# Keys and values of the first context pair, projected ahead of the last tile's turns and down product

## The chip, the core and the metric

The kernel runs on one core of one Trainium2 chip. The metric is device time in microseconds (us). Engines are called PE (TensorE, the matmul engine), ACT (ScalarE), DVE (VectorE), POOL (GpSimd) and SP (SyncE, which issues the large transfers). Each engine runs its own instructions in order, and waits on semaphores for the others.

## The reference

One decoder layer on 16 x 64 = 1024 tokens of width 512, in float32, with three parts, each followed by a residual sum and a layer norm:

```python
s = silu(x @ w_gate.T)                  # 1376 hidden columns
s[the half of each row smallest in |s|] = 0
x = layernorm(x + (s * (x @ w_up.T)) @ w_down.T)

q, k, v = (proj(z, W, b) for z in (x, ctx, ctx))   # 16 heads x 8 x 4 components m
q, k, v = (z + 0.1 * amp * einsum('bhsdi,hij->bhsdj', z, interference) for z in (q, k, v))
w = softmax(einsum('bhqdm,bhkdm->bhqkm', q, k) / sqrt(8), over keys)
x = layernorm(x + einsum('bhqkm,bhkdm->bhqdm', w, v) @ Wo.T + bo)

probs = softmax(x @ W_router.T); w = its two largest, normalised
lora = einsum('ter,eor,te->to', einsum('td,erd->ter', x, lora_A), lora_B, w) * 2
x = layernorm(x + x @ W_base.T + b_base + lora)
```

k and v depend on `ctx_4096` and weights alone, q on the first part's output.

## The kernel before

The tokens are NT = 8 tiles of 128 rows. Each factor of a large product is kept as a high and a low float32r part, and a product is three matmuls (`mm3`).

*Weights.* A weight is loaded in panels, each into a slot of SBUF (`slot_no`), and turned by PE in units of four matmuls into a PSUM bank (`turn_units`, `bank_of`). ACT copies the high part to the weight's home (`units_hi`), DVE writes the low part (`units_lo`); then the bank is free. Units of Wk, Wv and Wq multiply by `blk`, which folds the interference in ("folding units"); those of Wo, the adapters and W_base transpose. `REST` holds these 23 units.

*First part.* For each tile PE runs gate and up products. ACT applies silu and counts signs at four guesses of a threshold (`count`). DVE multiplies (`product`) and finds the exact threshold (`search_count`, `search_first`, `search_second`, `search_pick`). PE sums a flag (`flag_sum`), DVE reads it and masks the products (`apply_mask`, semaphore `masked`); a slow bisection runs only if the flag is set. Then PE turns the masked products (`h_turn_down`), ACT and DVE split them (`h_evac`, `h_lo`), and PE runs the down product of 33 matmuls into bank M0 (`down_mm`). While DVE searches tile t+1, PE runs the down product of tile t and the gate and up products of tile t+1. After the last tile's up product there is no further tile.

*Last tile.* Before the last mask PE turns six units (Wk and half of Wv). The last tile's turned products go through banks M1, M0, M1 in turn, each waiting for the one before. Beside each of the first 11 pairs of the down product stands one unit. Then `FIRST_PAIR` follows: q, k and v of the first two tiles with the context's turns and the last six units between them. W_base and the adapters share slots with earlier weights, and the loads of Wq, the context, Wo and the rest wait for the slots' units and for the last mask.

*Attention.* For each of 8 tiles there are 8 turns (`scores`, `row_max`, `less_max`, `exps`, `prob_turn`, `pT_evac`, `weighted_v`, `normalise`), and the projections of the next pair and the third part stand between them. POOL copies keys into `kx` (`keys_out`), ACT queries into `qx` (`queries_out`).

*Order.* The order is written out by hand, engine by engine. `phase(...)` lays several uses over one region of SBUF, so a buffer's home decides from when it may be written.

Of the kernel before, what the change touches and what calls it, by code (L numbers as in the profile page):

```python
# [5 lines left out]
P = 128  # L6
# [32 lines left out]
def decoder_kernel(nc, x, ctx_in, w_gate, w_up, w_down, wq, bq, wk, bk, wv, bv, interference, amp, wo, bo,  # L39
# [23 lines left out]
    with ExitStack() as stack:  # L63
# [81 lines left out]
        V3 = A0 + 2 * I - 4 * D - VX  # L145
        with ExitStack() as attention_phase:
            wc, s_c0, rows_f, c_d0, c_d1, c_h, vx3_f, s_c1, c_m1, c_p1, c_c, c_y = phase(attention_phase, "attn", [
                ("weights", W0, WC, F32R), ("s0", WC, 4 * D, F32), ("rows", WC + 4 * D, 3 * D, F32),
                ("d0", D0, IC * D, F32), ("d1", D1, IC * D, F32), ("pair", H0, 4 * D, F32R), ("vx3", V3, VX, F32),
                ("s1", V3 + VX, 4 * D, F32), ("m1", A1, I, F32), ("p1", A1 + I, I, F32), ("first", C0, 4 * D, F32R),  # L150
                ("y", Y0, D, F32)])
# [18 lines left out]
        pairT2 = chunked(split_pair(c_h, 0, 2 * D), KC)  # L170
        firstT2 = chunked(split_pair(c_c, 0, 2 * D), KC)
# [19 lines left out]
        kb, qb = (c_d1[:, n * 2 * D:(n + 1) * 2 * D].rearrange("p (c t) -> p c t", c=KC) for n in range(2))  # L191
        pT = [c_d1[:, (4 + n) * D:(5 + n) * D] for n in range(2)]
        yb = c_d1[:, 6 * D:8 * D].rearrange("p (a n) -> p a n", a=2)
        bo_f, bb_f, attn_f = (rows_f[:, n * D:(n + 1) * D] for n in range(3))
        attn_n = attn_f.rearrange("p (b f) -> p b f", b=BT)
# [3 lines left out]
        sub = [s_c1[:, n * D:(n + 1) * D] for n in range(2)]  # L199
        pr = [s_c1[:, (2 + n) * D:(3 + n) * D] for n in range(2)]  # L200
        x2 = c_y[:, :]
        vx_flat = [c_d0[:, 4096:4096 + VX], c_p1[:, 0:VX], c_d1[:, 8 * D:8 * D + VX], vx3_f[:, :]]
# [33 lines left out]
        def turned_bank(t, g):  # L236

            return (M1, M0, M1)[g] if t == NT - 1 else ps[:, g, :]
# [13 lines left out]
            x2_done xb1_done xb2_done k_mm kb_done kx_done q_mm qb_done qx_done v_mm vx_done x2T_mm x2T_done  # L252
# [5 lines left out]
        stage_sem = [sem(f"stage{i}") for i in range(9)]  # L258
# [7 lines left out]
        slots = [s_d0[:, :], s_d1[:, :], s_d2[:, :], s_d3[:, :], s_a1[:, :], x_slot, s_h[:, :], s_c0[:, :], s_c1[:, :]]  # L266
        SLOTS = len(slots)
        slot_no = [0, 1, 2, 3, 4, 5, 6, 4, 5, 7, 8, 7, 8, 7, 8]
# [60 lines left out]
        square_panel(w_base, wb2, "plain")  # L329
# [3 lines left out]
        for oc in range(KC):  # L333
# [8 lines left out]
             (lbT[:, :],), P, D)])  # L342

# [4 lines left out]
        for n, (_, units) in enumerate(panels):  # L348
            for unit in units:
# [12 lines left out]
        R0, R1 = 6, 6 + IC  # L362

        FIRST_PAIR = ("q_0", "unit", "ctx_a", "unit", "q_1", "unit", "ctx_b", "unit", "k_0", "unit", "k_1", "unit",
                      "v_a", "v_b")
        assert len(REST) == R1 + FIRST_PAIR.count("unit")

        def bank_of(u):
            if u in GATE_UP or u in DOWN:
                return (3, 4, 5, 7)[u % 4]  # L370
            return (u - REST[0]) % 6
# [38 lines left out]
        def _(sp):  # L410
            def load_ctx(k):
                if k >= 2:
                    sp.wait_ge(sm["cT_mm"], k - 1)
                sp.dma_start(cnat[k % 2], cf[k * P:(k + 1) * P, :]).then_inc(sm[f"ctx_loaded{k % 2}"], 16)

            sp.dma_start(xs[:, 0, :], xf[0:P, :]).then_inc(sm["x_first"], 16)
            for n, (loads, _) in enumerate(panels):
# [5 lines left out]
                if n == 10:  # L423
                    sp.wait_ge(sm["hT_mm"], 3 * (NT - 1))
# [13 lines left out]
                if n == 10:  # L438
                    for b, d in ((bo, bo_f), (b_base, bb_f)):
                        sp.dma_start(d, b.rearrange("(a n) -> a n", a=1).to_broadcast([P, D])).then_inc(sm["bias_rows"], 16)  # L440

            for k in range(2, 4):
                load_ctx(k)
            for u in range(NT + 2):
# [13 lines left out]
        def _(pool):  # L458
# [65 lines left out]
            for t in range(NT):  # L524
                thresholds(t)
                if t >= 1:
                    rstd_("v1_done", "r1_done", t - 1)

            pool.wait_ge(sm["down_mm"], NT)
            step_(nc.gpsimd.memset(kx, 0.0))  # L530
            rstd_("v1_done", "r1_done", NT - 1)
            pool.wait_ge(sm["r1_done"], NT)
            pool.wait_ge(sm["x1_done"], NT)

# [7 lines left out]

            for j in range(VXN - 1):
                vx_zeros(j)
# [13 lines left out]

            pool.wait_ge(sm["bias_rows"], 32)
            pool.wait_ge(sm["unit_mm"], NUNITS)  # L560
            vx_zeros(VXN - 1)
            keys_out(0, 0)
# [43 lines left out]
        def _(pe):  # L606
# [65 lines left out]
            def up_part(t, n):  # L672
                cols = slice(n * 512, min(I, n * 512 + 512))
                for c in range(KC):
                    ins = mm3(up_ps[:, cols], [v[:, c, :] for v in xT2[t % 2]], [v[:, c, cols] for v in wu2],
# [18 lines left out]
            def h_turn_down(t, beside=()):  # L694
# [1089 lines left out]
```

## Time and profile before

| | us |
|---|---|
| median of 3 runs (585.46 to 587.46) | 586.92 |
| the profiled execution | 587.33 |
| its span, first to last instruction | 585.6 |
| PE busy | 538.2 (92%) |
| DVE busy | 388.6 (66%) |
| ACT busy | 266.5 (46%) |
| POOL busy | 115.3 (20%) |

The mean granted TensorE clock is 0.977 of full speed. The profile's strip cuts the span into 40 slices of 14.64 us; a digit is the busy share, or the granted clock, in tenths (9 is 90% or more):

```profile
PE   5999799999999998688999999999999999999974
PEclk9999899999999999689999999999999999999987
```

Times in the rows count from the first instruction. "Idle before" and the engine behind the arrow name what an instruction waited for. Matmuls overlap, so the distance from start to start is what one costs, not its length.

### The profile page before, as it was taken

Reading aid. Unit: us, or ns where it says so; the run is one execution under the profiler, and the core shown is the slowest. Engines: PE = TensorE matmul, PEld = TensorE weight load, DVE = VectorE, ACT = ScalarE, POOL = GpSimd, SP = SyncE. Lnnn points to the kernel's source line nnn. Section 1 sums busy time; section 2 is a strip of 40 time slices with the busy share of each in tenths; the row PEclk is TensorE's granted clock in tenths of the full one; section 3 lists DMA queues with packets and bytes.
Section 4 is the critical chain, followed back from the end, with each engine's and each line's share of the span. In section 5 each row is a group of like instructions: output and inputs, shape, how many; then the busy total and the mean of one; then the engine's idle time right before and its main releaser. Section 6 shows DMA issues by size and latency. Waiting matters only on the chain.

```text
span 585.6 us, 8992 instructions
## 1 busy us (share of the span) xinstructions
PE 538.2 (92%) x3184; PEld 462.2 (79%) x3184; DVE 388.6 (66%) x938; ACT 266.5 (46%) x493; POOL 115.3 (20%) x288
## 2 busy tenths in 40 slices
PE   5999799999999998688999999999999999999974
PEld 4888688888888887578778897888978889778752
DVE  3569666676757768643565667865678656878654
ACT  3486425336263453243525465335644455555431
POOL 6020102203022120004211030210312102232041
PEclk9999899999999999689999999999999999999987
DMA  8741000000000006062100001000000000000000
GB/s 254 252 146 61 13 0 2 0 1 2 0 2 0 1 25 227 27 183 46 36 1 1 1 1 37 19 2 18 2 2 19 0 19 2 2 19 4 15 1 36
DMA packets 15311, 21.65 MB, mean 37 GB/s; under 512 B 4953, under 2 KB 5465, under 8 KB 15265
## 3 DMA queue, kind: packets, MB, share of 16 engines
q1 hardware_dynamic: 15104, 21.06, 11.1%
q8 instruction: 25, 0.41, 0.3%
q0 software_dynamic: 160, 0.01, 0.2%
q14 instruction: 22, 0.17, 0.1%
HBM read 18.96 MB, written 2.10 MB: 36 GB/s over the span
## 4 chain that ended last, share of the span: by engine, by line
PE 74%; DVE 14%; ACT 4%; issue 3%; DMA 3%; POOL 1%; DVEq 0%; SPq 0%; POOLq 0%; ACTq 0%
PE ps L629 13%; PE ps L631 12%; PE ps L630 12%; PE ps L890 7%; PE ps L866 6%; PE ps L643 4%; PE ps L876 4%; PE ps L721 3%; PE ps L729 3%; PE ps L722 3%; DVE smax L1507 2%; DVE attn_s L1516 2%; DMA setup_d<-in_L_attn_w_gate 2%; PE ps L710 1%; PE ps L838 1%
## 5 line engine op out<-in xcount | busy, mean ns | idle before, releaser
L1140 ACT ACTIVATE attn_s<-attn_s 128x512 f32<-128x512 f32 x64 | 40.2, 629 | 74.0 <-DVE attn_s L1516 73.8
L629 PE MATMUL ps<-ffn_w,ffn_x 128*128 128x512 f32 (+1 forms) x192 | 73.0, 380 | 0.2 <-DVE ffn_wd L405 0.2
L631 PE MATMUL ps<-ffn_w,ffn_x 128*128 128x512 f32 (+1 forms) x192 | 71.3, 371 | 0.0
L630 PE MATMUL ps<-ffn_w,ffn_x 128*128 128x512 f32 (+1 forms) x192 | 71.2, 371 | 0.0
L866 PE MATMUL ps<-attn_d 128*128 128x256 f32 x256 | 66.8, 383 | 0.4 <-POOL attn_d L554 0.4
L1507 DVE TENSOR_REDUCE smax<-ps 128x8 f32<-128x512 f32 x64 | 44.0, 687 | 23.4 <-PE ps L866 22.7
L1107 ACT ACTIVATE lbT<-ffn_mag,tneg 128x1376 fp8e4<-128x1376 f32 x32 | 46.2, 1443 | 18.7 <-POOL tneg L521 18.0
L866 PEld LDWEIGHTS ps<-attn_d 128*128 128x128 f32 x256 | 45.2, 190 | 7.9 <-issue 2.4
L1516 DVE TENSOR_TENSOR attn_s<-ps,smax 128x512 f32<-128x512 f32 x64 | 44.2, 691 | 2.2
L876 PE MATMUL ps<-ident,attn_s 128*128 128x128 f32 x256 | 39.3, 276 | 4.7 <-ACT attn_s L1140 4.5
L1084 ACT ACTIVATE ffn_prod<-ps 128x1376 f32<-128x1376 f32 x8 | 10.6, 1321 | 68.1 <-PE ps L631 68.1
L629 PEld LDWEIGHTS ps<-ffn_w,ffn_x 128*128 128x128 f32 x192 | 36.4, 189 | 6.2 <-DVE ffn_wd L405 0.4
L1072 ACT ACTIVATE attn_d<-ps 128x512 f32<-128x512 f32 x64 | 37.2, 581 | 8.6 <-PE ps L876 8.6
L876 PEld LDWEIGHTS ps<-ident,attn_s 128*128 128x128 f32 x256 | 30.0, 140 | 13.8 <-ACT attn_s L1140 10.3
L630 PEld LDWEIGHTS ps<-ffn_w,ffn_x 128*128 128x128 f32 x192 | 36.3, 189 | 5.5
L631 PEld LDWEIGHTS ps<-ffn_w,ffn_x 128*128 128x128 f32 x192 | 36.2, 188 | 5.6
L721 PE MATMUL ps<-ffn_wd,ffn_h 128*128 128x512 f32 (+1 forms) x88 | 37.7, 428 | 0.1
L554 POOL COPY attn_d<-attn_d 32x256 f32<-32x256 f32 x64 | 25.2, 393 | 61.5 <-PE ps L866 58.0
L722 PE MATMUL ps<-ffn_wd,ffn_h 128*128 128x512 f32 (+1 forms) x88 | 35.9, 408 | 0.0
L629 PE MATMUL ps<-attn_pair,attn_weights 128*128 128x256 f32 x112 | 33.1, 295 | 1.5 <-DVE attn_pair L1632 1.5
L890 PE MATMUL ps<-attn_d 128*128 128x66 f32 x256 | 33.2, 273 | 0.2 <-DVE attn_rows L1542 0.2
L505 POOL TENSOR_SCALAR veps<-mv 128x1 f32<-128x1 f32 x16 | 3.5, 221 | 146.8 <-DVE mv L1438 146.7
(218 smaller groups left out, 1234.9 us busy)
## 6 DMA issues: line engine op xcount, KB each, us to landing
setup_d<-in_L_attn_w_gate SPq DMA_DIRECT2D x2, 1024.0 KB, 7.9
attn_m<-in_ctx SPq DMA_DIRECT2D x8, 256.0 KB, 2.7
out<-attn_d SPq DMA_DIRECT2D x8, 256.0 KB, 2.0
setup_d<-in_L_attn_w_up SPq DMA_DIRECT2D x1, 1024.0 KB, 13.3
setup_a<-in_L_attn_w_up SPq DMA_DIRECT2D x1, 1024.0 KB, 15.5
setup_h<-in_L_attn_w_down SPq DMA_DIRECT2D x1, 1024.0 KB, 13.8
setup_a<-in_L_attn_w_down SPq DMA_DIRECT2D x1, 1024.0 KB, 5.0
xs<-in_x SPq DMA_DIRECT2D x1, 1024.0 KB, 5.0
```

What stands on the lines that cost most here:

```text
L629: mm(dst, a[1], b[0], start=first, stop=False)
L630: mm(dst, a[0], b[1], start=False, stop=False)
L631: return mm(dst, a[0], b[0], start=False, stop=last)
L721: mm(M0[:, :], hT2[0][0:m, c, :], wdT2[1][0:m, c, :], start=(c == 0), stop=False)
L722: mm(M0[:, :], hT2[0][0:m, c, :], wdT2[0][0:m, c, :], start=False, stop=False)
L866: ins = mm(score_ps[g % 2][:, mp * 256:(mp + 1) * 256], qx[:, c, b, 2 * mp:2 * mp + 2, :], kx[:, c, b, :, :], start=True, stop=True)
L876: ins = nc.tensor.transpose(ptr_ps[g % 2][:, k4 * P:(k4 + 1) * P], pr[g % 2][:, k4 * P:(k4 + 1) * P], ident[:])
L890: ins = mm(av_ps[:, o0:o0 + 2 * W33], pT[g % 2][:, k4 * P:(k4 + 1) * P], vx[u % VXN][:, b, 2 * c + hp, :, :], start=True, stop=True)
L1107: nc.scalar.activation(signs, mag[t % 2], ACT.Sign, bias=tneg[:, t % 2, i:i + 1], accum_out=scol[:, t % 2, i:i + 1], saturate=False).then_ ...
L1140: nc.scalar.activation(pr[g % 2], sub[g % 2], ACT.Exp).then_inc(sm["exp_done"], 1)
L1507: V.tensor_reduce(smax[:, g % 2, :], sc, AX.X, ALU.max).then_inc(sm["max_done"], 1)
L1516: V.tensor_tensor(sub[g % 2].rearrange("p (r k) -> p r k", k=S), sc, mb, ALU.subtract).then_inc(sm["sub_done"], 1)
```

## The change

1. *Order of the last tile.* Before the mask PE now turns all of Wk and Wv, the first two context tiles between them, and projects k and v of the first pair. The flag's sum stands inside the second tile's v. The last tile's products are turned like those of other tiles, into banks 0 to 2. Beside the down pairs stand the units of Wq, Wo and the adapters. After the down product follow half of q, the four W_base units, the other half of q, and the attention loop.
2. *Homes and slots.* The first context tiles and their turned form lie in Wo's home, two load slots in W_base's home, the first two v buffers in the region of `mag0` and `prod0`. k, the bias rows, `sub` and `pr` move too. SP loads Wk, two context tiles, Wv and Wo right after the last up product.
3. *Queries.* The first queries are copied in two halves (`first_queries`, semaphore `qx_early`), and the first two turns need the first half only.
4. *Setup.* All four counts of tile 0 stand before ACT's copies of the first down panel. PE runs the first gate part of tile 1 ahead of that panel; the third panel is turned inside tile 0's down product, and tile 0's flag is summed inside tile 1's up product.

The core of the diff:

```diff
+        WO, WB = 6 * KC * D, 8 * KC * D
+        V3 = H0 + 4 * D
+            first_ctx, first_cnat, s_b0, s_b1 = phase(first_phase, "first", [
+                ("ctx", WO, 4 * D, F32R), ("cnat", WO + 4 * D, 2 * D, F32), ("b0", WB, 4 * D, F32), ("b1", WB + 4 * D, 4 * D, F32)])
...
-            return (M1, M0, M1)[g] if t == NT - 1 else ps[:, g, :]
+            return ps[:, g, :]
...
-        slot_no = [0, 1, 2, 3, 4, 5, 6, 4, 5, 7, 8, 7, 8, 7, 8]
+        slot_no = [0, 1, 2, 3, 4, 5, 6, 4, 5, 7, 8, 7, 9, 8, 7]
...
+        WK, WV, BESIDE, BASE = REST[0:4], REST[4:8], REST[8:8 + IC], REST[8 + IC:]
+        REST_BANKS = (0, 1, 2, 3, 0, 1, 2, 3, 5, 3, 4, 5, 3, 4, 5, 3, 4, 5, 3, 5, 3, 4, 2)
...
-                if n == 12:
-                    sp.wait_ge(sm["masked"], NT)
-                    load_ctx(0)
-                    load_ctx(1)
+                if n == 9:
+                    load_ctx(0)
+                    load_ctx(1)
+            sp.wait_ge(sm["masked"], NT)
             for k in range(2, 4):
                 load_ctx(k)
+            sp.wait_ge(sm["down_mm"], NT)
...
+                if t == NT - 1:
+                    pool.wait_ge(sm["hT_mm"], 3 * (NT - 1))
+                    vx_zeros(0)
+                    vx_zeros(1)
+            pool.wait_ge(sm["down_mm"], NT)
+            step_(nc.gpsimd.memset(kx, 0.0))
+            keys_out(0, 0)
...
+                    if t == 0 and c == 2:
+                        pe.wait_ge(sm["prod_done"], 2)
+                        panel_units(8)
...
+            pe.wait_ge(sm["silu_done"], 1)
+            gate_part(1, 0)
             pe.wait_ge(sm["prod_done"], 1)
             pe.wait_ge(sm["bias_done"], 2)
             panel_units(6)
-            pe.wait_ge(sm["silu_done"], 1)
-            gate_part(1, 0)
+            gate_part(1, 1)
             panel_units(7)
-            gate_part(1, 1)
             gate_part(1, 2)
-            panel_units(8)
...
+                    if k == 1 and c == 2:
+                        flag_sum(NT - 1)
...
+            turn_units(WK)
+            ctx_turn(0, ps[:, 4, :])
+            ctx_turn(1, ps[:, 5, :])
+            turn_units(WV, REST[0])
+            pe.wait_ge(sm["cT_lo"], 2)
+            project_turned(wk2, ps[:, 4, :], (0, 1), "k_mm", ctxT2)
+            project_turned(wk2, ps[:, 5, :], (2, 3), "k_mm", ctxT2)
+            pe.wait_ge(*evac_of(WV[-1]))
+            values(0, ps[:, 3, :])
+            pe.wait_ge(sm["kb_done"], 1)
+            values(1, ps[:, 4, :])
             h_turn_down(NT - 1, [lambda c=c: beside_down(c) for c in range(IC)])
+            project_turned(wq2, M1, (0, 1), "q_mm", firstT2)
+            turn_units(BASE, REST[0])
+            pe.wait_ge(sm["y1_done"], NT)
+            project_turned(wq2, M0, (2, 3), "q_mm", firstT2)
...
-            for i in range(COUNTS - 1):
+            for i in range(COUNTS):
                 count(0, i)
             units_hi(act, DOWN_PANELS[0])
-            count(0, COUNTS - 1)
```

How the instructions stand on two engines, at the three places that matter:

PE between the down product of the seventh tile and that of the last, before. `attn_s` and `blk` are the units of Wk and Wv, `flag` the flag's sum, `ffn_prod` the masked products:

```order
L729 MATMUL ps<-ffn_wd,ffn_h 128x512 x11
L643 MATMUL ps<-blk,attn_s 128x128 x24
L662 MATMUL ps<-half,flag 1x1
L710 MATMUL ps<-ident,ffn_prod 128x128 x10
L710 MATMUL ps<-ident,ffn_prod 96x128
L721 MATMUL ps<-ffn_wd,ffn_h 128x512
```

The same place in the changed kernel, its beginning and its end (`first_cnat` is the context, `first_ctx` its turned form):

```order
L734 MATMUL ps<-ffn_wd,ffn_h 128x512 x11
L648 MATMUL ps<-blk,attn_s 128x128 x16
L790 MATMUL ps<-ident,first_cnat 128x128 x8
L648 MATMUL ps<-blk,first_b 128x128 x16
L634 MATMUL ps<-first_ctx,attn_weights 128x256
...
L634 MATMUL ps<-attn_weights,first_ctx 128x512
L635 MATMUL ps<-attn_weights,first_ctx 128x512
L636 MATMUL ps<-attn_weights,first_ctx 128x512
L712 MATMUL ps<-ident,ffn_prod 128x128 x10
L712 MATMUL ps<-ident,ffn_prod 96x128
L721 MATMUL ps<-ffn_wd,ffn_h 128x512
```

k (48 matmuls of 256 columns) and v (24 of 512) now stand between the units and the turns of the masked products.

DVE around the last mask, before, the flag's read and then what follows the mask (L1444 is the seventh tile's residual sum, L1433 the mask, L405 the units' low parts):

```order
L1414 TENSOR_REDUCE flag<-flag 128x1
L1444 TENSOR_TENSOR ffn_y<-ps,xs 128x512
L1437 BN_STATS stats<-ffn_y 128x6
L1438 BN_AGGR mv<-stats 128x2
L1428 TENSOR_SCALAR flag_all<-ps 1x1
...
L1433 SCALAR_TENSOR_TENSOR ffn_prod<-ffn_mag,thr,ffn_prod 128x1376
L1451 TENSOR_SCALAR xs<-ffn_y,mv,rstd 128x512
L405 TENSOR_TENSOR attn_weights<-ps,attn_weights 128x512 x6
L1461 TENSOR_TENSOR ffn_h<-ps,ffn_h 128x512 x2
```

In the changed kernel, the same place (L1479 is v's evacuation):

```order
L1416 TENSOR_REDUCE flag<-flag 128x1
L1479 TENSOR_TENSOR attn_vx<-ps,bv_f 64x8x32 x4
L1430 TENSOR_SCALAR flag_all<-ps 1x1
...
L1435 SCALAR_TENSOR_TENSOR ffn_prod<-ffn_mag,thr,ffn_prod 128x1376
L1446 TENSOR_TENSOR ffn_y<-ps,xs 128x512
L1439 BN_STATS stats<-ffn_y 128x6
L1440 BN_AGGR mv<-stats 128x2
L1479 TENSOR_TENSOR attn_vx<-ps,bv_f 64x8x32 x4
L1463 TENSOR_TENSOR ffn_h<-ps,ffn_h 128x512 x2
```

The residual sum went behind the mask, v's first tile came ahead of the flag's read, v's second ahead of the last tile's low parts, and the units' low parts went into the search.

DVE in the setup, the search of tile 0, before (L405 on `ffn_wd` are low parts of the down panels, L1392 the end of the counting step, L1395 and L1399 the maxima):

```order
L1392 TENSOR_TENSOR ffn_cand<-ffn_cand,ffn_mag 128x1376
L405 TENSOR_TENSOR ffn_wd<-ps,ffn_wd 128x512 x4
L1395 MAX top<-ffn_cand 128x8
L405 TENSOR_TENSOR ffn_wd<-ps,ffn_wd 128x512 x2
L405 TENSOR_TENSOR ffn_wd<-ps,ffn_wd 96x512
L1398 MATCH_REPLACE ffn_cand<-top,ffn_cand 128x1376
```

and in the changed kernel:

```order
L1394 TENSOR_TENSOR ffn_cand<-ffn_cand,ffn_mag 128x1376
L411 TENSOR_TENSOR ffn_wd<-ps,ffn_wd 128x512 x4
L1397 MAX top<-ffn_cand 128x8
L411 TENSOR_TENSOR ffn_wd<-ps,ffn_wd 128x512 x4
L1400 MATCH_REPLACE ffn_cand<-top,ffn_cand 128x1376
```

The first panel's four low parts, which stood ahead of the counting step, moved behind it, and the third panel's three moved out of this search.

## Rows read from the trace of the kernel before

**Rows 1.** PE's waits from 205 to 300 us: who waited for whom, total, times, longest

```profile
PE ps L710 <- DVE ffn_prod L1433: 3.9, 1, 3.9
PE ps L710 <- DVE ffn_h L1461: 2.7, 1, 2.7
PE ps L643 <- DMA attn_s<-in_L_xattn_Wo: 1.9, 1, 1.9
```

**Rows 2.** Windows: busy us by engine (PE, PEld, DVE, ACT, POOL), granted clock, DMA

```profile
68.00:71.40 3.40, 3.40 (x10) 2.61 (x9) 1.85 (x5) 2.85 (x5) 0.34 (x1) 0.55 0.02 5
236.80:244.80 8.00, 5.33 (x22) 4.43 (x22) 5.80 (x11) 1.74 (x4) 0.00 (x0) 0.50 0.00 0
255.70:259.00 3.30, 3.30 (x15) 3.00 (x14) 1.49 (x3) 1.25 (x3) 0.00 (x0) 0.53 0.29 110
```

**Rows 3.** Timeline of the setup: start, us, engine, line, operation, idle before and its releaser

```profile
42.06 0.41 PE L643 MATMUL ps<-ident,setup_h 128*128 128x128 f32 x2 [0.96 <-issue]
...
44.65 1.46 ACT L1107 ACTIVATE lbT<-ffn_mag,tneg 128x1376 fp8e4<-128x1376 f32 x1
46.24 0.17 DVE L1382 TENSOR_SCALAR ccol<-scol 128x4 f32<-128x4 f32 x1 [0.40 <-ACT lbT L1107]
...
64.38 1.65 DVE L1433 SCALAR_TENSOR_TENSOR ffn_prod<-ffn_mag,thr,ffn_prod 128x1376 f32<-128x1376 f32 x1 [1.16 <-issue]
66.18 1.39 PE L710 MATMUL ps<-ident,ffn_prod 128*128 128x128 f32 x11 [3.14 <-DVE ffn_prod L1433]
...
76.84 0.40 PE L629 MATMUL ps<-ffn_w,ffn_x 128*128 128x512 f32 x1
```

**Rows 4.** Timeline of PE from the last tile to the first scores

```profile
225.76 0.94 PE L643 MATMUL ps<-blk,attn_s 128*128 128x128 f32 x7
...
246.30 0.48 PE L721 MATMUL ps<-ffn_wd,ffn_h 128*128 128x512 f32 x1
...
247.66 0.48 PE L721 MATMUL ps<-ffn_wd,ffn_h 128*128 128x512 f32 x1
...
277.10 0.39 PE L629 MATMUL ps<-attn_pair,attn_weights 128*128 128x256 f32 x1
...
280.07 0.60 PE L643 MATMUL ps<-ident,attn_s 128*128 128x128 f32 x4
280.43 0.48 PE L629 MATMUL ps<-attn_weights,attn_pair 128*128 128x512 f32 x1
...
286.00 0.38 PE L866 MATMUL ps<-attn_d 128*128 128x256 f32 x1
```

**Rows 5.** Timeline of DVE in the last tile's search and mask

```profile
222.41 0.17 DVE L1382 TENSOR_SCALAR ccol<-scol 128x4 f32<-128x4 f32 x1 [2.17 <-ACT lbT L1107]
...
226.06 1.59 DVE L1395 MAX8 top<-ffn_cand 128x8 f32<-128x1376 f32 x1
227.69 0.09 DVE L1398 MATCH_VALUE_LOAD ffn_cand<-top,ffn_cand 128x8 f32 x1
...
231.01 0.15 DVE L1403 TENSOR_SCALAR flag<-lo 128x1 f32<-128x1 f32 x1
...
232.56 0.69 DVE L1444 TENSOR_TENSOR ffn_y<-ps,xs 128x512 f32<-128x512 f32 x1
...
235.09 1.65 DVE L1433 SCALAR_TENSOR_TENSOR ffn_prod<-ffn_mag,thr,ffn_prod 128x1376 f32<-128x1376 f32 x1 [0.86 <-DVE flag_all L1428]
```

**Rows 6.** Groups by line from 225 to 300 us: count, busy us, mean ns, idle before

```profile
L405 DVE TENSOR_TENSOR attn_weights<-ps,attn_weights 128x512 fp32r<-128x512 f32 x20 | 13.3, 687 | 13.4 <-ACT attn_weights L398 13.4
...
L1555 DVE TENSOR_TENSOR attn_p<-ps,bv_f 64x256 f32<-64x256 f32 x4 | 1.7, 423 | 1.0 <-PE ps L631 0.9
```

**Rows 7.** Window while Wk and Wv load: the last number is GB/s

```profile
220.00:224.00 4.00, 4.00 (x19) 3.28 (x18) 1.69 (x11) 1.83 (x4) 0.34 (x1) 1.00 0.96 344
```

**Rows 8.** Groups of the whole span: weighted sums over v by its home

```profile
L890 PE MATMUL ps<-attn_vx,attn_d 128*128 128x66 f32 x128 | 16.7, 273 | 0.4 <-DVE attn_m L1542 0.4
...
L890 PE MATMUL ps<-attn_p,attn_d 128*128 128x66 f32 x128 | 16.2, 270 | 0.0
```

More of the change, by code:

```diff
@@ L257, in decoder_kernel @@
         sm = {n: sem(n) for n in names}
-        stage_sem = [sem(f"stage{i}") for i in range(9)]
+        stage_sem = [sem(f"stage{i}") for i in range(10)]
         panels = []
@@ L975, in _ @@
-            for bank in range(6):
-                pe.wait_ge(*evac_of(last_in(bank, NUNITS)))
+            pe.wait_ge(sm["silu_done"], NT)
+            pe.wait_ge(sm["prod_done"], NT)
+            turn_units(WK)
[5 more added lines that the diff above has]
+            project_turned(wk2, ps[:, 5, :], (2, 3), "k_mm", ctxT2)
@@ L1108, in count, with pair_cols, ctx_hi, biased @@
                                      accum_out=scol[:, t % 2, i:i + 1], saturate=False).then_inc(sm["counted"], 1)
+            def pair_cols(k):
+                return slice((k % 2) * P, (k % 2 + 1) * P)
+            def ctx_hi(k, bank):
+                act.wait_ge(sm["cT_mm"], k + 1)
+                if k >= 2:
+                    act.wait_ge(sm["q_mm"], 2 * (k // 2))
+                cp((ctxT2 if k < 2 else pairT2)[0][:, :, pair_cols(k)], bank.rearrange("p (c t) -> p c t", c=KC)).then_inc(sm["cT_done"], 1)
+            def biased(w_sem, bank, bias, dst, free, done, p, half_):
+                act.wait_ge(sm[w_sem], 2 * p + half_ + 1)
+                if p >= 1:
+                    act.wait_ge(sm[free], 16 * p)
+                for f in range(2):
+                    ins = nc.scalar.activation(dst[:, 2 * half_ + f, :], bank[:, f * 2 * P:(f + 1) * 2 * P], ACT.Identity,
+                                               bias=bias[:, 2 * half_ + f:2 * half_ + f + 1])
+                ins.then_inc(sm[done], 1)
             x_evac(0)
@@ L1185, in norm3, with first_queries @@
                                      bias=shift_of[t % 2][:, 0:1]).then_inc(sm["x3_done"], 1)
+            def first_queries(cs, done):
+                if cs[0] == 0:
+                    act.wait_ge(sm["down_mm"], NT)
+                act.wait_ge(sm["qb_done"], cs[0] // 2 + 1)
+                half_ = slice(cs[0], cs[-1] + 1)
+                for m in range(M):
+                    nc.scalar.activation(qx[:, half_, 0, m, :], qb[:, half_, 0:S],
+                                         ACT.Copy, scale=mcol[:, m:m + 1]).then_inc(sm[done], 1)
             def queries_out(u, b):
@@ L1465, in h_lo, with values_out, pair_lo @@
                     ins.then_inc(sm["hT_low"], 1)
+            def values_out(k, bank=M1):
+                dve.wait_ge(sm["v_mm"], k + 1)
+                if k < VXN:
+                    dve.wait_ge(sm["vx_zero"], 3 * k + 3)
+                else:
+                    dve.wait_ge(sm["av_mm"], 8 * (k - VXN + 1))
+                for b in range(BT):
+                    for h2 in range(2):
+                        rows = slice(S * b, S * b + S)
+                        fv = lambda z: z.rearrange("p (a h f) -> p a h f", h=2, f=M * DK)[:, :, h2, :]
+                        V.tensor_tensor(vx[k % VXN][S * h2:S * h2 + S, b, :, h2, 0:M * DK], fv(bank[rows, :]),
+                                        fv(bv_f[rows, :]), ALU.add).then_inc(sm["vx_done"], 1)
+            def pair_lo(k, bank, hi_sem, done, dst2=pairT2):
+                dve.wait_ge(sm[hi_sem], k + 1)
+                cols = slice((k % 2) * P, (k % 2 + 1) * P)
+                V.tensor_tensor(dst2[1][:, :, cols], bank.rearrange("p (c t) -> p c t", c=KC),
+                                dst2[0][:, :, cols].bitcast(F32), ALU.subtract).then_inc(sm[done], 1)
             x_lo(0)
```

253 lines of the change are left out of this document (93 added, 160 removed).

## The prediction

> **What bounds the kernel now.** I read the span and the engines' busy shares first (TensorE, PE, 538.2 of 585.6 us), then the strip of slices with the granted clock, where the reader sees two dents: one near a tenth of the span, a deeper one near four tenths. Only there is PE not fed. The list of PE's waits around the second dent names three long ones: 3.9 us for the masked products of the last tile, 2.7 us in the middle of its turns, 1.9 us for the load of Wo [rows 1]. The windows show what follows such waits: the clock granted in the next microseconds is 0.5, that is 1.2 GHz, for 8.0 us after the first pair and for about 3.3 us after the third [rows 2]. The setup has the same pair: 3.1 us of waiting for the first mask at 66.18, then 3.4 us at 0.55 [rows 2, 3]. Elsewhere (tiles 1 to 6, the attention loop) PE leads and the diff changes no instruction's size there.
>
> **Prices.** From start to start on PE [rows 4]: a down pair with one folding unit of four matmuls 1.36 us; 24 narrow matmuls (half a k or q projection) 2.97; 24 wide ones (v of two tiles) 5.57, so 0.232 each; a turning unit of four transposes 0.36, taken as 0.4. A folding unit is then 1.36 - 2 x 0.232 = 0.90. On VectorE (DVE) [rows 5]: counting step of the search 3.65 (222.41 to 226.06), first maxima 1.63, second 3.32, picking 1.55, mask 1.65; a low part 0.69, one tile's v evacuation 4 x 0.423 = 1.7 [rows 6]; from the flag's read to the mask's start 0.15 + 1.16 = 1.3 [rows 3].
>
> **The last tile, step by step.** From 225.76 to the first scores at 286.00 PE takes 60.2 us [rows 4]. Its work there: 12 folding units 10.8, 11 turning units 4.4, 4 turns 1.6, the tile's own turns 1.4, 33 down matmuls 7.7, k and q 11.9, v 5.6: 43.4 us. So 16.8 us are waits and slow clock. The change reorders this work and removes none of it.
>
> PE now runs ahead of the mask: four Wk units 3.6, two context turns 0.8, four Wv units 3.6, k 5.9, v 5.6. Started at 225.76 it is through at 245.3. The price of this is paid on DVE, which is in order: behind the counting step (226.06) stand six low parts, which end with PE's context turns at about 232.2; first maxima to 233.8; four low parts (2.8) to 236.6; second maxima to 239.9; picking to 241.4. Next in its queue is the evacuation of v's first tile, which waits for PE (242.5) and ends at 244.3. Everything behind it waits: the flag's read (PE's flag sum, inside v's second tile, is done by then), 1.3, the mask 1.65. So the mask ends at 247.3, not at 236.7 as before [rows 5]: 10.6 us later, and PE waits 2.0 us instead of 3.9.
>
> After the mask: turns 1.4, then eleven down pairs 5.1, four folding units 3.6, seven turning units 2.8, two turns 0.8, eleven low matmuls 2.6. One stall I add: the fourth unit reuses the bank of the first, whose low part stands on DVE behind the residual sum, the second v evacuation and the low parts of the products; that costs 0.6. Sum 16.9, so 264.2. Then half of q 3.0, four base units 1.6, the other half 3.0: first scores at 271.8, which is 14.2 us earlier. The three banks of the tile's turns no longer wait for each other, so the 2.7 us go; Wo is loaded some 30 us before its use, so the 1.9 us go.
>
> Costs I take as nothing, with their cover: GpSimd clears the keys' home and copies the first keys after the down product, beside the 7.5 us of q and base units; the four base low parts on DVE (2.8) lie beside the second half of q (3.0), and if that cover fails the first row maximum is late by up to 2.8. SyncE now issues Wk, two context tiles, Wv and Wo in one go after the last up product. While Wk and Wv came in, the core drew 344 GB/s [rows 7]; the 3.7 MB now issued from 217 on need 10.7 us at that, to about 227.9. Wk, first in the queue, is wanted at 225.8 and Wv at 230.2. Wq waits for the Wk units, the adapters for the Wv units and W_base for the Wq units; all three are wanted over 7 us after that. The late context tiles and bias rows queue behind W_base and are read only in the attention loop.
> The Trainium skill, "DMA: Bandwidth & Descriptors" (Queues, rings and completion order), says that completion is not in order of issue even on one issuing engine. By that Wk could land with the last of the 3.7 MB, 2.1 us after PE wants it, and the sum would be 2.1 us less; no run here shows it.
>
> What these two waits do to the clock is not in the trace of this order; I bound it. Below: no fall, 0. Above: a fall as after the 3.9 us, 8.0 us at half clock, which costs 4.0 of PE work. The nearest row is the Wo wait: 1.9 us without matmuls was followed by some 3.3 us at 0.53 [rows 1, 2]. A wait of 2.0 lies next to it, so I take 3.4 us at half clock, 1.7. The last tile then gives 14.2 - 1.7 = 12.5.
>
> **The setup.** The fourth count of tile 0 stood on ScalarE behind four evacuations of the first down panel and ran at 44.65; the search began at 46.24 [rows 3]. Now the counts come first, and from the third count's end I place it at 42.2, so the search begins at 43.9 (2.4 earlier). It then runs as counting, four low parts, first maxima, four low parts, second maxima, picking: 3.65 + 2.8 + 1.6 + 2.8 + 3.3 + 1.55 = 15.7, to 59.6. PE does the first gate part where it waited 1.0 for the biases, and leaves the third panel's 12 transposes (1.3, three turning units, rounded up) to the down product, so it is through with the up product 2.3 us earlier; it was through, flag sum included, at 66.18 - 3.14 = 63.0 [rows 3], so now near 60.5. The flag sum now stands in that product's last third and not behind it; mask end 59.7 + 1.3 + 1.65 = 62.65 instead of 64.38 + 1.65 = 66.0. PE waits 2.2 instead of 3.1. Down starts 3.5 us earlier, is longer by 1.3 for the 12 transposes, and PE reaches the gate product of tile 2 at 62.75 + 1.4 + 7.7 + 1.3 = 73.1, or 74.8 with the same fall of the clock as before. Before it was 76.84 [rows 3]. So 2.0 with a fall and 3.7 without; by the same nearest row I take 2.0. The next mask has slack, since search and counts of tile 1 keep their times and PE arrives there only 2 us earlier.
>
> **Sum.** 12.5 + 2.0 = 14.5 us. The profiled execution took 587.33 (span 585.6), so 572.8; the median of the runs shown is 0.4 lower, so I say 572.4.
>
> **Rivals.** (A) The clock holds through both shorter waits. For it: both are shorter than the ones they replace. Against it: the 1.9 us before Wo. Gain 14.2 + 3.7 = 17.9: 569.0. The Trainium skill, "TensorE: Matmul & The Clock Gate" (Why this matters for your kernels), warns of idle gaps between bursts only where they are longer than these two; by it A would be the case. The trace disagrees: after 1.9 us the granted clock was 0.53.
> (B) The mask slips further, since DVE alternates between waiting for PE, for ScalarE and the search, six times in a row, each hand-over with a cost that I set at zero. At 0.3 us each the wait grows by 1.8 to the old 3.9, and the clock then stays low as it did there, 4.0 instead of 1.7: 4.1 us less, 576.5.
> (C) The attention start is held by something other than PE, the first keys or the first query copies, so that only the setup's gain is left: 585. Against it: before, scores followed v's last matmul without a wait [rows 4].
> (D) Slower: scores' differences, probabilities and v lie at other addresses, and all 64 turns of the loop use them. If that cost more than 14.5 / 64 = 0.23 us a turn, the loss would outweigh the gain; at 0.3 us it is 591.6. Against it: weighted sums over v in two different homes took 273 and 270 ns [rows 8].
>
> **How the numbers follow.** Forecast 0.48 (570.5 to 575), A 0.2, B 0.24, C 0.03, D 0.05. The range runs from below A to above B: 568 to 578; it leaves out C, D and the end of B. This measurement can tell about 0.3%, 1.8 us, from no change. Forecast, A and B are faster; C is split between faster and no change, D between no change and slower; so faster 0.93, no change 0.03, slower 0.04.
>
> **What would show it.** First scores near 273.5 less the setup's 2 (so about 271.5 on the new time axis); the last mask's end 10 to 11 us after the place that it had; PE's longest wait near it about 2 us; no wait for Wo; one stretch of half clock behind each of the two mask waits; the gate product of tile 2 near 75. I am wrong in the main step if the wait for the mask is over 4 us, if the first scores come later than 277, or if the loop's turns are longer than before.

## The result and the profile after

The changed kernel takes 571.32 us (median of four runs, 571.12 to 573.24) against 587.19 for the kernel before in the same session; the ratio is 0.9746, 95% interval 0.9723 to 0.9769. The forecast was 572.4 in a range of 568 to 578. The profiled execution took 573.24 us with a span of 571.5, so the two profiled spans differ by 14.1 us. Cut at five places that both traces show on PE, the difference is this (us; the tile numbers count from 0):

| stretch | before | after | difference |
|---|---|---|---|
| start to the first gate product | 15.05 | 15.21 | +0.16 |
| to the turns of tile 0 behind the first mask | 51.13 | 47.60 | -3.53 |
| to the turns of tile 1 | 26.42 | 29.44 | +3.02 |
| to the first unit of Wk | 133.16 | 133.24 | +0.08 |
| to the first scores | 60.24 | 45.87 | -14.37 |
| to the end | 299.60 | 300.14 | +0.54 |

The last tile gives everything. The setup is 3.5 us ahead at the turns of tile 0 and has lost nearly all of it again 30 us later; part of that is the third panel's transposes, which moved from the one stretch into the other, part is new waiting (below). The last stretch is 0.54 us longer: at the loop's start PE now waits 1.58 us for ScalarE's first exponentials, where it waited 0.58 us twice.

The list of PE's waits from 205 to 300 us, against [rows 1]. The two long waits for the turns' banks and for Wo are gone, that for the last mask is 1.5 us (L883 is in the attention loop):

```profile
PE ps L883 <- ACT attn_p L1163: 3.4, 3, 1.6
PE ps L712 <- DVE ffn_prod L1435: 1.5, 1, 1.5
```

Two more waits of the kernel before are gone, for the flag's sum and for a tile of x that is being turned:

```profile
PE ps L629 <- DVE attn_pair L1632: 1.5, 1, 1.5
PE ps L662 <- DVE flag L1414: 1.4, 1, 1.4
```

The timeline of PE from the last tile to the first scores, against [rows 4] (start, us, engine, line, operation, idle before and its releaser). Folding units, context turns, k and v come first, then the masked turns, the down product, q and the scores:

```profile
225.49 3.73 PE L648 MATMUL ps<-blk,attn_s 128*128 128x128 f32 x32
...
239.26 0.40 PE L634 MATMUL ps<-attn_weights,first_ctx 128*128 128x512 f32 x1
...
244.38 0.40 PE L634 MATMUL ps<-attn_weights,first_ctx 128*128 128x512 f32 x1
246.75 1.42 PE L712 MATMUL ps<-ident,ffn_prod 128*128 128x128 f32 x11 [1.51 <-DVE ffn_prod L1435]
248.72 1.05 PE L648 MATMUL ps<-blk,attn_s 128*128 128x128 f32 x8
...
261.26 2.76 PE L734 MATMUL ps<-ffn_wd,ffn_h 128*128 128x512 f32 x11
...
271.36 1.03 PE L873 MATMUL ps<-attn_d 128*128 128x256 f32 x4
```

The same stretch on DVE, against [rows 5]: the evacuation of v's first tile (L1479) stands between picking and the flag's read (L1430), as forecast, and the mask ends at 246.69.

```profile
231.70 1.58 DVE L1397 MAX8 top<-ffn_cand 128x8 f32<-128x1376 f32 x1
233.31 2.48 DVE L411 TENSOR_TENSOR attn_weights<-ps,attn_weights 128x512 fp32r<-128x512 f32 x4
...
237.39 1.59 DVE L1401 MAX8 top<-ffn_cand 128x8 f32<-128x1376 f32 x1
...
242.21 1.78 DVE L1479 TENSOR_TENSOR attn_vx<-ps,bv_f 64x256 f32<-64x256 f32 x4 [1.57 <-PE ps L636]
244.03 0.14 DVE L1430 TENSOR_SCALAR flag_all<-ps 1x1 f32<-1x1 f32 x1
245.04 1.65 DVE L1435 SCALAR_TENSOR_TENSOR ffn_prod<-ffn_mag,thr,ffn_prod 128x1376 f32<-128x1376 f32 x1 [0.87 <-DVE flag_all L1430]
```

How much of the 14.37 us was waiting and how much a slow clock, one row of windows for each kernel shows (length, then PE's busy time and number of matmuls; the granted clock follows the busy times). Before:

```profile
225.76:286.00 60.24, 48.78 (x323) 44.28 (x322) 31.46 (x58) 22.69 (x44) 11.46 (x25) 0.89 0.29 80
```

After:

```profile
225.49:271.36 45.87, 44.34 (x324) 40.41 (x323) 32.05 (x60) 20.16 (x41) 7.36 (x15) 1.00 0.35 105
```

PE was not busy for 60.24 - 48.78 = 11.46 us before and for 1.53 after: 9.93 us of waits (3.92, 2.67, 1.94, 1.52 and 1.41 before, 1.51 after). The same matmuls were busy 48.78 us at a mean clock of 0.89 and 44.34 at 1.00: 4.44 us, which I put down to the clock. 9.93 + 4.44 = 14.37. The order, the banks and the earlier loads were not run apart; the share of each is read from these waits alone.

The setup, against [rows 3]. PE waits 1.98 us for the first mask instead of 3.14 and reaches the gate product of tile 2 at 74.80 instead of 76.84:

```profile
62.81 1.39 PE L712 MATMUL ps<-ident,ffn_prod 128*128 128x128 f32 x11 [1.98 <-DVE ffn_prod L1435]
...
66.92 1.82 PE L648 MATMUL ps<-ident,xs 128*128 128x128 f32 x12
...
74.80 0.40 PE L634 MATMUL ps<-ffn_w,ffn_x 128*128 128x512 f32 x1
```

A new wait stands behind it: the turning of x for tile 3 waits for the residual sum of tile 0.

```profile
82.14 0.32 PE L636 MATMUL ps<-ffn_w,ffn_x 128*128 128x352 f32 x1
83.95 0.63 PE L661 MATMUL ps<-ident,xs 128*128 128x128 f32 x4 [1.50 <-DVE ffn_y L1446]
```

On DVE that sum comes behind the search of tile 1, which starts at 72.99 instead of 71.88. The releaser is a count of ScalarE (ACT, L1106). After:

```profile
72.99 0.17 DVE L1384 TENSOR_SCALAR ccol<-scol 128x4 f32<-128x4 f32 x1 [2.58 <-ACT lbT L1106]
...
83.13 0.68 DVE L1446 TENSOR_TENSOR ffn_y<-ps,xs 128x512 f32<-128x512 f32 x1
```

Before:

```profile
71.88 0.17 DVE L1382 TENSOR_SCALAR ccol<-scol 128x4 f32<-128x4 f32 x1 [2.03 <-ACT lbT L1107]
...
82.02 0.68 DVE L1444 TENSOR_TENSOR ffn_y<-ps,xs 128x512 f32<-128x512 f32 x1
```

And on ACT the third panel's three copies (L404) now stand ahead of those counts:

```profile
63.48 1.52 ACT L1071 ACTIVATE ffn_h<-ps 128x512 fp32r<-128x512 f32 x4 [4.07 <-PE ps L712]
67.90 1.57 ACT L404 ACTIVATE ffn_wd<-ps 128x512 fp32r<-128x512 f32 x3 [2.90 <-PE ps L648]
69.34 1.44 ACT L1106 ACTIVATE lbT<-ffn_mag,tneg 128x1376 fp8e4<-128x1376 f32 x1
```

Before, ACT had the same count at 68.23, straight behind its copies of the turned products:

```profile
66.84 1.52 ACT L1072 ACTIVATE ffn_h<-ps 128x512 fp32r<-128x512 f32 x4 [4.83 <-PE ps L710]
68.23 1.45 ACT L1107 ACTIVATE lbT<-ffn_mag,tneg 128x1376 fp8e4<-128x1376 f32 x1
```

Windows behind the three waits after, against [rows 2]: half clock behind the wait of 1.98 us only, full clock behind the two of 1.5:

```profile
64.60:68.00 3.40, 3.40 (x13) 2.71 (x13) 1.88 (x5) 0.50 (x3) 0.00 (x0) 0.56 0.00 0
84.00:88.00 4.00, 4.00 (x20) 3.06 (x21) 0.87 (x3) 3.31 (x5) 2.12 (x8) 1.00 0.00 0
246.80:250.80 4.00, 3.98 (x30) 3.60 (x31) 3.81 (x9) 2.12 (x5) 0.80 (x2) 1.00 0.00 0
```

### The profile page after: what moved, and what is told of

Its sections match the earlier page's. It is cut to its first block, busy times and chain, and to the rows that moved or that the text cites. A ratio compares the mean times of both kernels' runs of the same rounds, so it can differ in the third digit from the quotient of the medians.

```text
span 571.5 us, 8995 instructions
## 1 busy us (share of the span) xinstructions
PE 532.9 (93%) x3184; PEld 457.3 (80%) x3184; DVE 389.2 (68%) x938; ACT 267.7 (47%) x497; POOL 114.4 (20%) x288
## 4 chain that ended last, share of the span: by engine, by line
PE 76%; DVE 14%; ACT 3%; issue 3%; DMA 2%; POOL 1%; DVEq 0%; SPq 0%; POOLq 0%; ACTq 0%
PE ps L634 13%; PE ps L636 12%; PE ps L635 12%; PE ps L897 7%; PE ps L873 6%; PE ps L648 5%; PE ps L883 4%; PE ps L721 4%; PE ps L722 3%; PE ps L734 3%; DVE smax L1542 2%; DMA setup_d<-in_L_attn_w_gate 2%; DVE attn_d L1551 2%; PE ps L712 2%; PE ps L790 1%
## 5 line engine op out<-in xcount | busy, mean ns | idle before, releaser
L1163 ACT ACTIVATE attn_p<-attn_d 128x512 f32<-128x512 f32 x64 | 40.2, 629 | 68.7 <-DVE attn_d L1551 68.5
L1106 ACT ACTIVATE lbT<-ffn_mag,tneg 128x1376 fp8e4<-128x1376 f32 x32 | 46.2, 1442 | 17.6 <-POOL tneg L526 16.5
L897 PE MATMUL ps<-attn_vx,attn_d 128*128 128x66 f32 x384 | 49.5, 272 | 0.4 <-DVE attn_m L1577 0.4
L897 PEld LDWEIGHTS ps<-attn_vx,attn_d 128*128 128x128 f32 x384 | 46.6, 191 | 2.0 <-issue 0.7
L1551 DVE TENSOR_TENSOR attn_d<-ps,smax 128x512 f32<-128x512 f32 x64 | 44.2, 691 | 2.2
L883 PE MATMUL ps<-ident,attn_p 128*128 128x128 f32 x256 | 39.3, 276 | 5.6 <-ACT attn_p L1163 5.5
L883 PEld LDWEIGHTS ps<-ident,attn_p 128*128 128x128 f32 x256 | 30.1, 141 | 14.7 <-ACT attn_p L1163 11.2
L545 POOL COPY attn_d<-attn_rows 32x256 f32<-32x256 f32 x64 | 25.3, 396 | 59.4 <-PE ps L873 55.9
L721 PE MATMUL ps<-ffn_wd,ffn_h 128*128 128x512 f32 (+1 forms) x88 | 36.8, 418 | 0.1
L722 PE MATMUL ps<-ffn_wd,ffn_h 128*128 128x512 f32 (+1 forms) x88 | 35.2, 400 | 0.0
```

The lines of the kernel that those rows point to most:

```text
L721: mm(M0[:, :], hT2[0][0:m, c, :], wdT2[1][0:m, c, :], start=(c == 0), stop=False)
L722: mm(M0[:, :], hT2[0][0:m, c, :], wdT2[0][0:m, c, :], start=False, stop=False)
L883: ins = nc.tensor.transpose(ptr_ps[g % 2][:, k4 * P:(k4 + 1) * P], pr[g % 2][:, k4 * P:(k4 + 1) * P], ident[:])
L897: ins = mm(av_ps[:, o0:o0 + 2 * W33], pT[g % 2][:, k4 * P:(k4 + 1) * P], vx[u % VXN][:, b, 2 * c + hp, :, :], start=True, stop=True)
L1106: nc.scalar.activation(signs, mag[t % 2], ACT.Sign, bias=tneg[:, t % 2, i:i + 1], accum_out=scol[:, t % 2, i:i + 1], saturate=False).then_ ...
L1163: nc.scalar.activation(pr[g % 2], sub[g % 2], ACT.Exp).then_inc(sm["exp_done"], 1)
```

## The experiments

Each run is timed beside the kernel before on the same chip; its ratio to that kernel is given, since chips and sessions differ by up to 2 us (the kernel before had medians of 587.19, 585.49, 586.97 and 585.22). Within a session, medians are compared directly.

**One part at a time: the setup alone.** The kernel before with the edits of the setup on PE, ACT and DVE, for instance on DVE:

```diff
+            search_count(0)
             units_lo(dve, DOWN_PANELS[0])
-            search_count(0)
-            units_lo(dve, DOWN_PANELS[1])
             search_first()
-            units_lo(dve, DOWN_PANELS[2])
+            units_lo(dve, DOWN_PANELS[1])
             search_second()
```

> The kernel before with only the setup's new order; its last tile is the old one. Theory S (the setup's gain is given back): PE reaches the gate product of tile 2 near 74.8 instead of 76.84, then waits about 1.5 us at the turning of x for tile 3, for the residual sum of tile 0, because the search of tile 1 starts 1.1 us later; the first units of Wk come 0.3 us earlier than before: about 586.9 us, and 585 in executions in which the clock does not fall behind the first mask. Rival (the gain of 2 us is kept and something else cost it in the full change): 585 in every execution, and no wait for the residual sum.

Measured: 585.52 us against 585.49, ratio 1.000 (0.9977 to 1.0023). The trace has PE at the gate product of tile 2 at 74.30 and then both waits:

```profile
PE ps L712 <- DVE ffn_prod L1438: 2.0, 1, 2.0
PE ps L656 <- DVE ffn_y L1449: 1.5, 1, 1.5
```

Up to the turns of tile 0 it is 3.9 us ahead of the kernel before (47.26 us from the first gate product, against 51.13), at the first Wk unit 1.0 (209.7 against 210.7). So the rival is out: most of the setup's gain is given back by itself, whatever the last tile does. The rival's 585 us are 0.9963 of the 587.19 that it starts from, outside the interval. Theory S had 1.9 us less for executions without a fall of the clock; whether there were such is not seen in the median.

**The last tile alone.** The changed kernel with the setup in its old order (the diff above backwards).

> The changed kernel with the setup in its old order; only the last tile's new order, homes and load slots are left. Theory S: the last tile gives 14.4 us by itself (from the first Wk unit to the first scores 45.9 us instead of 60.2), no clock fall there: 572.8 us. Rival (the last tile's clock held only because the setup shifted it): the clock falls behind the wait for the last mask, 1.7 us more, 574.5.

Measured: 573.14 us, ratio 0.9788 (0.9756 to 0.9819). From the first Wk unit to the first scores 45.90 us, as in the full change, and no fall of the clock there. Behind the first mask, which PE again awaits for 3.1 us, the clock falls:

```profile
67.10:70.50 3.40, 3.40 (x11) 2.73 (x10) 2.25 (x5) 2.81 (x6) 0.34 (x1) 0.59 0.02 5
```

The last tile's 14.4 us do not need the setup's edits. The interval overlaps that of the full change, so by time what the setup adds to it is not told apart. In the traces it adds nothing up to the scores: from the first gate product to the first scores it is 255.75 us here, 256.15 and 255.41 in the two traces of the full change.

**The lost gain: residual sum of tile 0 earlier.** One instruction group moved on DVE:

```diff
                     search_first()
+                    if t == 0:
+                        sum1(0)
...
-                    else:
+                    elif t >= 1:
                         sum1(t)
                     apply_mask(t + 1)
```

> The changed kernel; the residual sum of tile 0 stands on DVE right behind the first maxima of tile 1's search and not behind the picking. Theory S: the wait of 1.5 us at the turning of x for tile 3 goes, nothing else waits; 1.5 us less than the changed kernel, about 569.8 us; first scores 1.5 us earlier. Rival: the sum (1.6 us) makes the search end later, and PE waits for the mask of tile 1 instead; within 0.5 us of 571.3.

Measured: 570.39 us, ratio 0.9738 (0.9707 to 0.9769), by the interval no different from the full change. The trace decides: the residual sum is done at 78.4, PE's list of waits up to 270 us has only the two masks (3.5 us together), and the turning of x follows without a wait at 81.75, 17.90 us behind the turns of tile 0 instead of 21.14:

```profile
77.72 0.69 DVE L1446 TENSOR_TENSOR ffn_y<-ps,xs 128x512 f32<-128x512 f32 x1
...
81.75 0.60 PE L661 MATMUL ps<-ident,xs 128*128 128x128 f32 x4
```

Not all of these 3.24 us come from the edit, since in this execution the clock did not fall behind the first mask although PE waited the same 1.98 us. The trace of the next run, which has the wait and no fall, takes 19.56 us for that stretch: by it 1.66 us go with the wait and 1.58 with the fall.

```profile
65.80:69.20 3.40, 3.40 (x23) 2.97 (x22) 2.96 (x8) 2.09 (x6) 0.00 (x0) 1.00 0.02 5
```

So the new wait is named rightly and can be removed; nothing else waits in its place (tile 1's turns follow its up product at once).

**The last mask ahead of v's evacuation.** The flag sum goes into v's first tile and both evacuations behind the mask:

```diff
-                    if k == 1 and c == 2:
+                    if k == 0 and c == 3:
                         flag_sum(NT - 1)
...
-                        values_out(0, ps[:, 3, :])
...
                         sum1(t)
+                        values_out(0, ps[:, 3, :])
                         values_out(1, ps[:, 4, :])
+                        units_lo(dve, BESIDE[0:1])
                         h_lo(NT - 1)
```

> The changed kernel; the last tile's flag sum stands in v's first tile, the evacuations of both tiles of v stand behind the last mask and the residual sum. Theory M (the evacuation of v's first tile ahead of the mask makes PE's wait): the mask ends near 244.1 instead of 246.7, PE does not wait for it, 1.5 us less, about 569.8 us; at most 1.0 us of it goes to a stall at the unit that reuses the first unit's bank (570.8). Rival: the bank of v's first tile comes free later and PE waits there for as long, 571.3 or more.

Measured: 572.28 us, ratio 0.9768 (0.9736 to 0.9799): inconclusive by time, six runs from 569.93 to 573.13. The trace of PE:

```profile
244.72 1.36 PE L712 MATMUL ps<-ident,ffn_prod 128*128 128x128 f32 x11
...
252.62 0.72 PE L648 MATMUL ps<-ident,first_b 128*128 128x128 f32 x4 [0.38 <-DVE attn_weights L411]
```

The turns start without a wait, one wait of 0.38 at a unit's bank is new, and the stretch from Wk to the scores is 44.60 us instead of 45.87: 1.27 of the 1.5 us are kept. So v's evacuation ahead of the mask was PE's wait. That the median does not show it may have a reason that the same trace shows: from the first scores to the end it takes 301.3 us instead of 300.1 (more on this below).

**The full change again, and both amendments.** First the measure for the session, unaltered:

> The full change once more, unaltered, as the measure for the three runs beside it. Theory S as the traces now have it: about 571.3 us; the wait of 1.98 us for the first mask is followed by a fall of the clock in some executions and not in others; the wait of 1.5 us for the residual sum of tile 0 is there in any case, and the clock does not fall behind the wait of 1.5 for the last mask. Rival: the clock's fall near 64 us belongs to the order of the setup and is there in every trace of it.

Measured: 572.02 us, ratio 0.9741 (0.9706 to 0.9776). Its trace repeats the first one: waits of 1.98, 1.51 and 1.51 us, half clock behind the first only, 45.87 us from Wk to the scores. With both amendments:

> The changed kernel with both amendments, the residual sum of tile 0 in the search and the evacuations of v behind the last mask. Theory: waits are added up along PE's path, so 1.5 for the sum and 1.1 for the mask (1.5 less the stall of 0.4) are gained, 2.6 us in all; from the turns of tile 0 to the first scores 203.9 us; median near 568.7. Rival: what is gained before the loop is given back by further falls of the clock at the end of the kernel, where from the first scores to the end it then takes 301 us or more: 570 to 571.3.

Measured: 569.44 us (567.28 to 569.84), ratio 0.9689 (0.9651 to 0.9727); its highest run is below the lowest of the six by the full change (570.95). 2.6 us were expected, 2.6 came. From the turns of tile 0 to the first scores 205.38 us against 208.22 for the full change in that session; the 203.9 expected leaves out a fall of the clock, which this execution had behind the first mask. From the scores to the end 299.8: the rival is out for this execution.

**How long a wait the clock bears.** To lengthen the wait for the last mask, DVE computes one row maximum (three, in the second kernel) ahead of it:

```diff
                         values_out(0, ps[:, 3, :])
+                        for n in range(1):
+                            V.tensor_reduce(spare[:, n:n + 1], ps[:, 3, 0:256], AX.X, ALU.max)
```

> The changed kernel; ahead of the last mask DVE takes one row maximum over 256 columns of a bank into a spare column, which nothing reads: about 0.43 us more on DVE, and so the wait for the last mask is about 1.95 us. Theory C (a wait near 2 us may be followed by a fall of the clock, one of 1.5 is not): 0.4 us more than the changed kernel without a fall, 2.1 more with one. Rival (the clock holds in the last tile whatever the wait): 0.4 more in every execution.

> As the run before with three such maxima: the wait for the last mask is about 2.8 us. Theory C: behind it the clock granted is 0.5 for 3.4 us or longer, so 1.3 for the wait and 1.7 or more for the clock, 3.0 us more than the changed kernel or worse. Rival (the clock holds): 1.3 more.

Measured: 572.88 us, ratio 0.9766 (0.9721 to 0.981), and 575.51, ratio 0.9799 (0.9756 to 0.9842); the full change beside them 572.02. The waits came out at 1.84 and 2.50 us (the maxima cost less than I set):

```profile
243.02 2.34 PE L713 MATMUL ps<-ident,ffn_prod 128*128 128x128 f32 x11 [1.84 <-DVE ffn_prod L1436]
```

```profile
247.46 1.64 PE L713 MATMUL ps<-ident,ffn_prod 128*128 128x128 f32 x11 [2.50 <-DVE ffn_prod L1436]
```

The clock fell behind both. With one maximum:

```profile
243.70:247.10 3.40, 3.40 (x17) 3.19 (x16) 3.24 (x8) 1.74 (x4) 0.80 (x2) 0.55 0.00 0
```

and with three:

```profile
249.00:252.40 3.40, 3.40 (x15) 3.10 (x15) 3.27 (x8) 1.25 (x4) 0.80 (x2) 0.57 0.00 0
```

From Wk to the scores they take 47.34 and 48.05 us instead of 45.87. 0.33 and 0.99 of that are the longer wait, so the fall costs 1.14 and 1.19 us in these two executions. The medians are 0.9 and 3.5 us above that of the full change; the first lies between the 0.4 expected without a fall and the 2.1 with one, the second above the 3.0. The rival (the clock holds in the last tile whatever the wait) falls.

**The first mask's wait shortened.** The flag sum of tile 0 one step earlier, in the kernel with both amendments, beside that kernel again:

```diff
-                    if t == 1 and n == 2 and c == 2:
+                    if t == 1 and n == 2 and c == 1:
                         flag_sum(0)
```

> The kernel with both amendments once more, as the measure for the run beside it: 569.4 us as in its first run; the wait for the first mask is 1.98 us, and a trace of it shows the clock falling behind it or not (of eight traces of this order so far five show the fall).

> Both amendments, and the flag sum of tile 0 one step of four earlier in the last third of the up product of tile 1, 0.56 us. Theory C (the wait for the first mask decides whether the clock falls, and a wait of 1.5 us is not followed by a fall): the wait shrinks from 1.98 to about 1.45 us, the clock stays at 1.0 behind it; 0.5 us less than the run beside it where that did not fall, 2.2 less where it did. Rival (PE now waits for the flag inside the up product, DVE being done with it only 0.7 us before the old place): the wait moves there, no gain.

Measured: both amendments 568.64 us, ratio 0.9711 (0.9681 to 0.9742); with the earlier flag sum 566.84, ratio 0.9664 (0.9631 to 0.9696). The difference of the medians is 1.8 us; the runs overlap (567.43 to 570.73 and 564.17 to 569.75). The traces are clear up to the scores. Both amendments waited 1.98 us, and the clock fell:

```profile
61.70:65.10 3.40, 3.40 (x14) 2.72 (x13) 2.51 (x5) 1.24 (x4) 0.00 (x0) 0.56 0.00 0
```

With the earlier flag sum PE waits 1.50 us and the clock holds:

```profile
62.80 1.39 PE L712 MATMUL ps<-ident,ffn_prod 128*128 128x128 f32 x11 [1.50 <-DVE ffn_prod L1435]
```

```profile
64.20:67.60 3.40, 3.39 (x21) 3.01 (x22) 2.95 (x7) 2.09 (x6) 0.00 (x0) 1.00 0.02 5
```

From the first gate product to the first scores 250.50 us instead of 252.33: 0.48 by the wait and 1.35 by the clock. PE waits nowhere for the flag, so the rival is out. But from the scores to the end this execution takes 301.3 us and the one beside it 299.7, so that only 0.26 of the 1.83 us is left there. Other executions kept more: the mean granted clock of the six is 0.995 twice, 0.992 once and 0.989 three times, the three with the higher clock are the fastest (564.17 to 566.49), and all six of the kernel beside it have 0.989. By its median this is the fastest kernel of the study.

## Why the prediction was right, and where it was not

The forecast of 14.5 us met 14.1 in the profiled executions and 15.9 between the medians. Two of its steps missed by nearly 2 us each, in opposite directions: the last tile gave 14.4 us instead of 12.5, the setup 0.3 instead of 2.0. That the sum came so close is luck.

**Last tile, work and waits: right.** The sum put the first scores at 271.8 for a start of Wk at 225.76; they came at 271.36 for 225.49, so the gross gain of 14.2 was 14.4. On the way: k and v end at 245.24 (245.3 forecast), v's evacuation stands ahead of the flag's read and ends at 243.99 (244.3), and the low matmuls end at 264.02 (264.2). The stall of 0.6 at the fourth unit was 0.2, seen in the distance of the down pairs around it, 1.55 instead of 1.36. Of the long waits only that for the mask is left. Wk was issued at 216.65 and landed 5.6 us later, at 222.3, over 3 us before its use; Wo, issued at 219.11, took 11.2 (DMA issues from 215 to 235 us, the last number is the time to landing):

```profile
attn_s<-in_L_xattn_Wk SPq DMA_DIRECT2D x1, 1024.0 KB, 5.6
...
first_b<-in_L_xattn_Wo SPq DMA_DIRECT2D x1, 1024.0 KB, 11.2
```

The Trainium skill, "DMA: Bandwidth & Descriptors" (Queues, rings and completion order), grants no order of completion; here the first issued was the earlier of the two, and the 2.1 us that the other case would have cost did not arise.

**"What these two waits do to the clock ... so I take 3.4 us at half clock, 1.7": failed in the last tile.** The clock stayed at 1.00, so rival A held there. The step before it was mis-sized: the wait was 1.5 us, not 2.0. I took the time from the flag's read to the mask from the setup, 0.15 + 1.16 [rows 3], where the row of the last tile itself had 0.86 idle [rows 5]; after it was 0.14 + 0.87. That is 0.3 of the 0.5 us; the other 0.2 is PE's own work from the first Wk unit to the end of v, 19.75 us instead of 19.54. With a wait of 1.84 us in the same place the clock does fall (the run with one maximum). So it was right to weigh the nearest row, the Wo wait of 1.9, and wrong to call a wait of about 2 certain when 0.3 us of error decides; the price was also too high, 1.14 to 1.19 us in the last tile instead of 1.7. The upper bound of 8.0 us at half clock was the length of the window in [rows 2], not of the stretch: before, the low clock lasted 10.24 us and began inside the wait of 3.9 us, not behind it.

```profile
234.90:245.14 10.24, 5.67 (x22) 4.78 (x23) 7.51 (x12) 1.74 (x4) 0.25 (x1) 0.50 0.00 0
```

**Setup up to the gate product of tile 2: right.** 74.80 forecast with a fall, 74.80 measured; search from 43.80 (43.9), mask ending at 62.66 (62.65), wait 1.98 (2.2), fall as assumed. In the setup the same 1.98 us were followed by a fall in six of nine traces and not in three. The Trainium skill, "TensorE: Matmul & The Clock Gate" (Why this matters for your kernels), warns only of gaps longer than that; the six falls here stood behind a shorter one.

**"The next mask has slack, since search and counts of tile 1 keep their times": failed.** They did not keep them. I followed the third panel to its new place on PE, but not its three copies on ACT: they stand ahead of the counts of tile 1, and the search starts 1.1 us later. And I looked at the wrong follower. The mask has slack; the residual sum, which stands behind the search on DVE, has not, and the turning of x for tile 3 waits for it. PE comes 2.0 us earlier and the sum 1.1 later, and of the setup's 2.04 us 0.27 are left at the first Wk unit. The run with the setup alone shows the loss by itself, the run with the earlier sum shows its cause.

**Rivals.** B (the mask slips to a wait of 3.9) did not come about: the six hand-overs on DVE cost no more than the sum, picking ended at 240.64 (241.4 forecast). C is out, since the first scores follow q without a wait. D is out: the loop's instructions on moved data took 687 ns for the row maximum and 691 for the difference before and after, and the weighted sums 272 and 273 ns, against [rows 8]:

```profile
L897 PE MATMUL ps<-attn_vx,attn_d 128*128 128x66 f32 x384 | 49.5, 272 | 0.4 <-DVE attn_m L1577 0.4
L897 PE MATMUL ps<-attn_d 128*128 128x66 f32 x128 | 16.6, 273 | 0.0
```

## What to carry to other kernels

Work that does not depend on a long chain can be put where the engine would wait for that chain, and that pays twice where the wait is followed by a slow clock; 4.4 of the 14.4 us came that way. When an instruction group is moved, follow it on every engine that it has a part on, and ask of each wait behind it not only whether the next mask but whether everything later in that queue keeps its time. Price a step with the row of its own place; where 0.3 us decide between two outcomes, both belong in the forecast with their chances.

## What the runs showed of the hardware

- In twelve traces, from 60 us on, no wait of PE between 1.4 and 1.6 us was followed by a fall of the granted clock to 0.5, unless a longer wait came in between. Waits of 1.84 to 2.24 us between 60 and 260 us were followed by one in nine cases of twelve, those of 2.5 us or more found or made it low every time. The same wait of 1.98 us in the same order of work gave both outcomes, so the length alone does not decide near 2 us. What else decides was not settled.
- A fall avoided is not always a gain. Before the end of the kernel PE waits twice for 1.9 us, in every trace. The clock fell behind one of the two in seven traces, where the scores to the end take 299.6 to 300.1 us, and behind both in five, with 301.3. Four of these five are the traces with no fall behind the first mask; the fifth is that with three maxima. The link is seen, its cause is open. It can explain why the medians of the amendments show less than their traces up to the scores. Behind the first of the two waits, in the changed kernel and in that with the earlier flag sum:

```profile
545.60:550.40 4.80, 3.33 (x16) 2.54 (x16) 1.80 (x4) 1.90 (x3) 2.15 (x4) 1.00 0.00 0
```

```profile
540.80:545.60 4.80, 4.80 (x16) 3.65 (x16) 0.57 (x1) 0.81 (x1) 2.09 (x3) 0.64 0.00 0
```

- The first gate product starts between 13.47 and 16.20 us in the twelve traces, with the same code ahead of it, which waits for loads; the two traces of the kernel with both amendments have 15.33 and 13.47. So amendments of 1 to 2 us were judged by stretches of the trace.
